# Token stage from two power tables: products on VectorE and GpSimd, sums on TensorE, turned into X by VectorE

### Which function is being tuned?

```python
def _L0_tok_ref(log_dt, inv_A_real, A_imag, B_ri, C_ri, L):
    dt = jnp.exp(log_dt)
    A = -jnp.exp(inv_A_real) + 1j * A_imag
    B = B_ri[..., 0] + 1j * B_ri[..., 1]
    C = C_ri[..., 0] + 1j * C_ri[..., 1]
    dtA = A * dt[:, None]
    dA = (1.0 + dtA / 2) / (1.0 - dtA / 2)
    C_term = C * B[None]
    log_dA = jnp.log(dA)
    V = jnp.exp(log_dA[:, :, None] * jnp.arange(L))
    K = 2.0 * jnp.einsum('chn,hnl->chl', C_term, V).real
    return K.astype(jnp.float32)
```

### What was edited?

The 256 powers of a pair become 8 x 32: a power l is 32a + j. One table, u, holds the powers 1 to 31 (and the 1) of dA; another, gs, holds 2B times the eight powers dA^(32a). Both are made once for all 128 columns, VectorE for 88 of them and GpSimd for 40. DMAs then lay the real and imaginary parts of one channel on the 128 partitions, so that a single contraction sums both. VectorE and GpSimd multiply C by the eight entries of gs, 512 elements to an instruction, five of eight instructions on VectorE, in eight blocks; for each channel TensorE multiplies a 64-wide product by the 32 powers of u, two matmuls each, 64 to a block of 32 channels, with the result spread over all eight PSUM banks. VectorE turns the sums out of PSUM straight into X with 16 transposes, the first eight of them behind the sixth block. C is loaded twice as large, in four DMAs. ScalarE only negates half of gs and issues DMAs. PSUM becomes one tensor with views in place of three.

In the diff, removed passages that stand in the kernel above are cut.

```diff
@@ -39,9 +39,8 @@
 BACK = 8
 ROWS_AHEAD = 4
 CHUNK = 1024
-S4_HP = 16
-S4_NB = P // S4_HP
-S4_DVE = 11
+S4_Q = 8
+S4_DVE = 88
 EPS = 1e-5
 
 
@@ -176,9 +175,8 @@
             sb, top = self.sb, self.top
             self.X = sb(top, "X", [P, NT, D])
             self.cst = sb(top, "cst", [P, constant_layout()[1]])
-            self.psS = top.enter_context(nc.psum_tensor("psS", [P, 4, 512], F32))
-            self.psT = top.enter_context(nc.psum_tensor("psT", [P, 2, 512], F32))
-            self.psY = top.enter_context(nc.psum_tensor("psY", [P, 2, 512], F32))
+            self.psAll = top.enter_context(nc.psum_tensor("psAll", [P, 8, 512], F32))
+            self.psS, self.psT, self.psY = self.psAll[:, 0:4], self.psAll[:, 4:6], self.psAll[:, 6:8]
 
             self.rows_in = nc.dram_tensor("rows_in", [SLOTS, D], F32, kind="Internal").ap()
             self.rows_out = nc.dram_tensor("rows_out", [SLOTS, D], F32, kind="Internal").ap()
@@ -211,6 +209,7 @@
             self.free, self.used = [], []
             self.stage_done = self.sem("stage_done")
             self.loaded = self.sem("loaded")
+            self.s4_loaded = self.sem("s4_loaded")
             self.rows_cleared = self.sem("rows_cleared")
             self.attention_loaded = self.sem("attention_loaded")
             self.scattered = self.sem("scattered", again=False)
@@ -226,16 +225,14 @@
     def memory_s4(self, s):
         sb = self.sb
         self.s4_small = sb(s, "s4_small", [P, 5, P])
-        self.s4_c = sb(s, "s4_c", [P, 2, NB, P])
-        self.s4_w = sb(s, "s4_w", [P, 8, 2, P])
         self.s4_tmp = sb(s, "s4_tmp", [P, 8, P])
-        self.s4_cb = sb(s, "s4_cb", [P, 2, 2, NB, P])
-        self.s4_prod = sb(s, "s4_prod", [P, 2, NB, P])
...
+        self.s4_sq = sb(s, "s4_sq", [P, 3, 2, P])
+        self.s4_c = sb(s, "s4_c", [P, 2, NB, 2 * P])
+        self.s4_u = sb(s, "s4_u", [P, 2, P, 32])
+        self.s4_v = sb(s, "s4_v", [P, 2 * P, 32])
+        self.s4_gs = sb(s, "s4_gs", [P, 3, P, 8])
+        self.s4_gp = sb(s, "s4_gp", [P, 2, 2 * P, 8])
+        self.s4_p = sb(s, "s4_p", [P, 2, 2, 4, S4_Q, NB, 8])
         self.s4_zero = sb(s, "s4_zero", [P, D])
 
     def memory_norm(self, s):
@@ -384,15 +381,17 @@
 
         def sp(e):
             e.dma_start(self.s4_small[:], A["s4_small"]).then_inc(self.loaded, 16)
-            e.dma_start(self.s4_c[:], A["s4_c"]).then_inc(self.loaded, 16)
             e.dma_start(self.cst[:], A["consts"]).then_inc(self.loaded, 16)
+            for r in range(2):
+                for g in range(2):
+                    e.dma_start(self.s4_c[64 * r:64 * r + 64, :, :, P * g:P * g + P], A["s4_c"][64 * g:64 * g + 64]).then_inc(self.s4_loaded, 16)
             e.wait_ge(cleared, 2)
             e.dma_start(X[0:NB, NT - 1, :], A["cls"].to_broadcast([NB, D])).then_inc(cls_loaded, 16)
 
             zero = self.s4_zero[:].unsqueeze(1)
             e.dma_start(self.rows_in.rearrange("(n p) d -> p n d", p=P),
                         zero.to_broadcast([P, SLOTS // P, D])).then_inc(self.rows_cleared, 16)
-            e.wait_ge(self.loaded, 48)
+            e.wait_ge(self.loaded, 32)
             e.wait_ge(cls_loaded, 16)
 
         def pool(e):
@@ -402,78 +401,104 @@
 
 
     def s4_tokens(self):
-        small, c, w, tmp, cb, prod = self.s4_small, self.s4_c, self.s4_w, self.s4_tmp, self.s4_cb, self.s4_prod
-        pw, v, t, kern, psS = self.s4_p, self.s4_v, self.s4_t, self.s4_k, self.psS
+        small, tmp, u, v, sq = self.s4_small, self.s4_tmp, self.s4_u, self.s4_v, self.s4_sq
+        gs, gp, c, X = self.s4_gs, self.s4_gp, self.s4_c, self.X
+        prod = self.s4_p[:].rearrange("p s m t q c a -> p (s m t q c a)").rearrange("p (m r h j) -> p m r h j", m=2, r=2, h=P)
         own_dve, own_pool = self.sem("s4_own_dve"), self.sem("s4_own_pool")
-        w_ready, zeroed = self.sem("s4_w_ready"), self.sem("s4_zeroed")
-        p_ready, p_kept = self.sem("s4_p_ready"), self.sem("s4_p_kept")
...
+        ones, w_ready, g_ready, g_negated, u_ready = (self.sem(f"s4_{n}") for n in ("ones", "w_ready", "g_ready", "g_negated", "u_ready"))
+        g_moved = self.sem("s4_g_moved")
+        v_moved = [self.sem(f"s4_v_moved{g}") for g in range(2)]
+        p_dve, p_pool, k_ready = self.sem("s4_p_dve"), self.sem("s4_p_pool"), self.sem("s4_k_ready")
+        QB = 32 // S4_Q
+        BLOCKS = 2 * QB
+        ON_POOL = ((3, 0), (3, 1), (2, 1))
+        def move_g(e, r):
+            for g in range(2):
+                e.dma_start(gp[64 * r:64 * r + 64, :, P * g:P * g + P], gs[64 * g:64 * g + 64, r:r + 2]).then_inc(g_moved, 16)
+        def move_u(e, r):
+            for g in range(2):
+                e.dma_start(v[64 * r:64 * r + 64, P * g:P * g + P], u[64 * g:64 * g + 64, r]).then_inc(v_moved[g], 16)
+        def sp(e):
+            e.wait_ge(g_ready, 2)
+            move_g(e, 0)
+            e.wait_ge(u_ready, 2)
+            move_u(e, 0)
+            e.wait_ge(self.rows_cleared, 16)
 
         def act(e):
-            e.nop().then_inc(k_moved, CREDIT)
-
...
+            e.wait_ge(g_ready, 2)
+            e.activation(gs[:, 2], gs[:, 0], ACT.Copy, scale=-1.0).then_inc(g_negated, 1)
+            e.wait_ge(g_negated, 1)
+            move_g(e, 1)
+            e.wait_ge(u_ready, 2)
+            move_u(e, 1)
+        def tables(e, own, a, z):
+            def wide(x, shape):
+                return x.to_broadcast([P, 2, z - a, shape])
+            def level(n, count):
+                t = prod[:, :, :, a:z, 0:count]
+                own.wait()
+                for m in range(2):
+                    own.did(e.tensor_tensor(t[:, m], u[:, :, a:z, 1:count + 1], wide(u[:, m:m + 1, a:z, n:n + 1], count), ALU.mult))
+                own.wait()
+                own.did(e.tensor_tensor(u[:, 0, a:z, n + 1:n + 1 + count], t[:, 0, 0], t[:, 1, 1], ALU.subtract))
+                return e.tensor_tensor(u[:, 1, a:z, n + 1:n + 1 + count], t[:, 0, 1], t[:, 1, 0], ALU.add)
+            own.did(e.tensor_scalar(gs[:, 0, a:z, 0], small[:, 0, a:z], 2.0, None, ALU.mult))
+            own.did(e.tensor_scalar(gs[:, 1, a:z, 0], small[:, 1, a:z], -2.0, None, ALU.mult))
+            for n in (1, 2, 4, 8):
+                own.did(level(n, n))
+            re, im = u[:, 0, a:z, 16], u[:, 1, a:z, 16]
+            for k in range(3):
+                own.wait()
+                own.did(e.tensor_tensor(prod[:, 0, 0, a:z, 0], re, re, ALU.mult))
+                own.did(e.tensor_tensor(prod[:, 0, 1, a:z, 0], im, im, ALU.mult))
+                own.did(e.tensor_tensor(prod[:, 1, 0, a:z, 0], re, im, ALU.mult))
+                own.wait()
+                own.did(e.tensor_tensor(sq[:, k, 0, a:z], prod[:, 0, 0, a:z, 0], prod[:, 0, 1, a:z, 0], ALU.subtract))
+                own.did(e.tensor_scalar(sq[:, k, 1, a:z], prod[:, 1, 0, a:z, 0], 2.0, None, ALU.mult))
+                re, im = sq[:, k, 0, a:z], sq[:, k, 1, a:z]
+            for k in range(3):
                 n = 1 << k
+                t = prod[:, :, :, a:z, 0:n]
                 own.wait()
-                re, im = v[:, slot, 0, a:z, 0:n], v[:, slot, 1, a:z, 0:n]
-                for m, (x, ri) in enumerate(((re, 0), (im, 1), (re, 1), (im, 0))):
-                    own.did(e.tensor_tensor(t[:, m, a:z, 0:n], x, wk(k, ri, n), ALU.mult))
+                for m in range(2):
+                    own.did(e.tensor_tensor(t[:, m], gs[:, 0:2, a:z, 0:n], wide(sq[:, k, m:m + 1, a:z].unsqueeze(3), n), ALU.mult))
                 own.wait()
-                own.did(e.tensor_tensor(v[:, slot, 0, a:z, n:2 * n], t[:, 0, a:z, 0:n], t[:, 1, a:z, 0:n], ALU.subtract))
-                last = e.tensor_tensor(v[:, slot, 1, a:z, n:2 * n], t[:, 2, a:z, 0:n], t[:, 3, a:z, 0:n], ALU.add)
...
+                own.did(e.tensor_tensor(gs[:, 0, a:z, n:2 * n], t[:, 0, 0], t[:, 1, 1], ALU.add))
+                own.did(e.tensor_tensor(gs[:, 1, a:z, n:2 * n], t[:, 0, 1], t[:, 1, 0], ALU.subtract))
+            own.wait()
+            e.nop().then_inc(g_ready, 1)
+            level(16, 15).then_inc(u_ready, 1)
+        def products(e, blk, mine, done):
+            g, k = divmod(blk, QB)
+            if blk >= 2:
+                e.wait_ge(k_ready, blk - 1)
+            for t, m in mine:
+                h = P * g + 32 * t + S4_Q * k
+                shape = [P, S4_Q, NB, 8]
+                left = c[:, m, :, h:h + S4_Q].rearrange("p c q -> p q c").unsqueeze(3).to_broadcast(shape)
+                right = gp[:, m, h:h + S4_Q].unsqueeze(2).to_broadcast(shape)
+                last = e.tensor_tensor(self.s4_p[:, blk % 2, m, t], left, right, ALU.mult)
+            last.then_inc(done, 1)
+        def products_ready(e):
+            e.wait_ge(self.s4_loaded, 64)
+            e.wait_ge(u_ready, 2)
+            e.wait_ge(g_moved, 64)
 
         def dve(e):
             own = Own(e, own_dve)
@@ -484,7 +509,7 @@
             def exponential():
 
                 x = small[:, 2:5:2]
-                k, r, q, two = (prod[:, 0, 2 * n:2 * n + 2] for n in range(4))
```

(101 more changed lines are left out.)

### What does the profiler show before the change?

How to read it: one execution, slowest core, us unless ns; L and a number is a source line. 1 busy time by engine, 2 the same in 40 slices (tenths; PEclk the granted TensorE clock), 3 DMA queues, 4 the chain that set the end, 5 groups by cost and what they waited for, 6 DMA issues and landing times.

```text
span 1800.5 us, 30954 instructions
## 1 busy us (share of the span) xinstructions
PE 1340.7 (74%) x10829; PEld 1106.1 (61%) x10829; DVE 967.5 (54%) x2008; ACT 492.4 (27%) x912; POOL 770.8 (43%) x857
## 2 busy tenths in 40 slices
PE   0011129888885499999999999869899853889980
PEld 0011119666654288889988988759444542778970
DVE  7999475445533743333333334673677446554562
ACT  0000015333330232222222222232455312333430
POOL 4888754112232273656556303460023311554534
PEclk9965559799998699999999999967799986899995
DMA  4000020000001142333233201110011111344523
GB/s 155 6 12 12 13 65 2 2 16 27 28 27 51 38 160 85 118 95 122 87 109 101 70 16 50 51 30 1 3 29 40 34 40 53 112 129 131 158 68 111
DMA packets 67508, 110.56 MB, mean 61 GB/s; under 512 B 15216, under 2 KB 49132, under 8 KB 67116
## 3 DMA queue, kind: packets, MB, share of 16 engines
q0 software_dynamic: 21248, 62.74, 11.6%
q1 hardware_dynamic: 46124, 45.95, 8.7%
HBM read 79.48 MB, written 26.81 MB: 59 GB/s over the span
## 4 chain that ended last, share of the span: by engine, by line
PE 63%; DVE 17%; issue 6%; SPq 4%; POOL 3%; DMA 3%; ACT 3%; DVEq 1%; ACTq 0%; POOLq 0%
PE psS L1550 21%; PE psY L1578 13%; DVE s_t L468 4%; PE psT L1564 4%; SPq L880 3%; PE psS L939 3%; PE psT L958 3%; PE psT L987 3%; PE psS L1012 2%; PE psS L905 2%; POOL rows_in L1646 2%; DVE rows_a L720 2%; ACT a_e L1101 1%; DVE s_v L471 1%; PE psY L919 1%
## 5 line engine op out<-in xcount | busy, mean ns | idle before, releaser
L1550 PE MATMUL psS<-w_hi,e_x 128*128 x800 | 269.0, 401 | 10.8 <-issue 10.8
L1578 PE MATMUL psY<-w_hi,e_hl 128*128 (+1 forms) x1368 | 270.0, 287 | 2.7 <-issue 1.6
L1578 PEld LDWEIGHTS psY<-w_hi,e_hl 128*128 128x128 f32 x1368 | 221.8, 192 | 5.4 <-issue 3.3
L1218 DVE TENSOR_REDUCE a_nm<-psS 128x2 f32<-128x482 f32 (+1 forms) x256 | 155.1, 670 | 78.5 <-PE psS L939 78.5
L1578 PE MATMUL psY<-w_lo,e_hl 128*128 (+1 forms) x684 | 193.9, 283 | 0.0
L1550 PEld LDWEIGHTS psS<-w_hi,e_x 128*128 128x128 f32 x800 | 151.4, 189 | 40.6 <-issue 11.5
L1726 DVE TENSOR_TENSOR e_h<-e_act,psS 128x512 f32<-128x512 f32 x114 | 78.4, 688 | 180.5 <-PE psS L1550 172.8
L606 PE MATMUL psS<-s_v,s_pb 128*32 128x128 f32 x512 | 29.1, 420 | 192.7 <-issue 102.8
L1550 PE MATMUL psS<-w_lo,e_x 128*128 x400 | 157.3, 393 | 0.0
L1676 POOL TENSOR_TENSOR w_lo<-w_stage,w_hi 128x1024 fp32r<-128x1024 f32 x64 | 153.3, 2396 | 5.4
L606 PEld LDWEIGHTS psS<-s_v,s_pb 128*32 128x32 f32 x512 | 25.2, 172 | 196.1 <-issue 105.4
(11 more groups left out here) (274 smaller groups left out, 2848.9 us busy)
## 6 DMA issues: line engine op xcount, KB each, us to landing
w_stage<-in_ffn POOLq DMA_DIRECT2D x64, 512.0 KB, 4.1
e_rows<-rows_in SPq DMA_DIRECT2D x80, 128.0 KB, 3.1
rows_out<-e_y SPq DMA_DIRECT2D x80, 128.0 KB, 2.2
a_q<-a_mt SPq DMA_DIRECT2D x512, 0.5 KB
a_R<-inv_dram POOLq DMA_DIRECT2D x64, 128.0 KB, 2.8
w_stage<-in_ffn SPq DMA_DIRECT2D x16, 512.0 KB, 4.3
rows_in<-s_zero SPq DMA_DIRECT2D x1, 5120.0 KB, 19.8
X<-s_k SPq DMA_DIRECT2D x32, 64.0 KB
```

Of the source, the lines that this page charges most:

```text
L1218: e.tensor_reduce(self.a_nm[:, s, r:8:4], SA[r].rearrange("p (i k) -> p i k", k=256)[:, :, 0:NK], AX, ALU.max, negate=True).then_inc(S["ma ...
L1550: m = e.matmul(psS[:, bank, :], x(z, dt), w_of(a, PW * j + (PW // DT) * dt + 512 * c, 512), start=k == 0, stop=k == 2 * DT + 1)
L1578: m = e.matmul(psY[:, 0, 0:D], self.e_hl[:, z, at], w_of(a, O2 + D * (4 * c + f), D), start=c == 0 and f == 0 and k == 0, stop=c == HALVES ...
```

### How fast was the old version?

| what | value |
|---|---|
| median of 3 runs | 1811.36 us (1797.62 to 1813.02) |
| the profiled execution's own time | 1802.38 us |
| its span in the trace | 1800.5 us |
| end of the token stage (first instruction of the layer norm) | 231.86 us |
| VectorE busy from 45 to 180 us | 127.4 of 135 us |
| GpSimd busy from 45 to 180 us | 119.2 of 135 us |
| TensorE busy from 45 to 180 us | 21.0 of 135 us |
| granted TensorE clock, 45 to 90 / 90 to 135 / 135 to 180 us | 1.00 / 0.62 / 0.54 |

### What happened to the run time?

New time over old: 0.9459, so faster.

The change makes the kernel faster: 1707.89 us (median of 4 runs, 1703.59 to 1722.92) against 1811.63 us (median of 4, 1797.62 to 1813.02). The ratio is 0.9459, with a 95% interval of 0.9401 to 0.9518. The profiled execution took 1703.59 us with a span of 1701.8 us; before it was 1802.38 us with 1800.5 us.

A forecast was written before the change was run, and what follows sets the result against it. VectorE and GpSimd bound the first stage; start at 19 to 24 us, tables 35 to 40, products 34, u stall 8 and end 7 put its end near 108 us, not 232, giving 1687 us (1662 to 1714).

The forecast's parts named there:

- The direction and the reason: Whole kernel: faster, chance 0.96, because arithmetic leaves the first stage's path on VectorE and GpSimd; 124 us saved of 1811.
- The sum for the first stage: Everything before the layer norm: factor, tables, products, moves and end add up to about 108 us in place of 232.
- VectorE and GpSimd set the stage: First stage: both engines are almost always busy doubling powers until 231.86 us, so they set its length.
- TensorE would hide: Products in the first stage: 64 matmuls take 3.6 us and hide behind VectorE's and GpSimd's work.
- the two instructions held beside GpSimd's large memsets: Start of the stage: without these 3.7 and 3.6 us, dA is ready at about 19 us, or 24, not 25.5.
- Tables in 35 to 40 us on either engine: Making the power tables: 49 instructions, some 21,000 elements on VectorE and 9,600 on GpSimd, 35 to 40 us.
- GpSimd's price by the element, 2.9 ns: Tables: GpSimd's 9,600 elements were costed at 2.9 ns each, against 1.44 ns an element on VectorE.
- Products in 34 us: Eight blocks: VectorE 5 x 0.74 us and GpSimd 3 x 1.2 to 1.5 us each, 34 us in all.
- A wait of 8 us for the moves of u: Moving table u by DMA, 4 MB, may stall the second block of products by some 8 us.
- Last matmuls and transposes in 7 us: End of the first stage: the last matmuls and the transposes add about 7 us.
- The rival of the forecast: First stage: products and small table instructions three times slower, moves queued behind loads; stage 240 us, kernel 1820; slower 0.02.

The follow-up runs named there:

- the four complete kernels: Kernel before (1811.63 us), changed kernel (1707.89 us), and each with GpSimd's share moved to VectorE alone (1781.26 us and 1695.77 us).

### Why was the prediction right in the total, and where its sum failed?

The forecast was 1687 us, in a range of 1662 to 1714 us; the kernel took 1707.89 us. The direction and the reason hold. The sum for the first stage, which the forecast had end at 108 us, was 29 us too short.

The main cause of the 104 us gained is that much less arithmetic goes through VectorE and GpSimd, which set the length of the first stage. The stage ended at 136.81 us in place of 231.86 us, and that is 95.05 of the 98.7 us between the spans of the two traces. Before, 128 powers of each pair were made by doubling, 96.8 thousand elements on each partition over the two engines; now two short tables and the products need 63.4 thousand. That the saved arithmetic is the cause, and not merely less interference between the engines, was shown by taking GpSimd out of both kernels: the stage then ended at 208.80 us with the old method and at 123.45 us with the new one, 85.35 us apart. On that pair, where VectorE works alone, the saving can be read off in pieces:

| piece, with VectorE alone | old method | new method |
|---|---|---|
| start, until the factor is there | 25.6 us | 25.4 us |
| squares and coefficients, until 56.0 us | 30.4 us | none |
| doubling; tables and products | 139.4 us | 40.4 + 38.8 us |
| waits for TensorE behind the moves of u | none | 9.5 us |
| first eight transposes | none | 2.7 us |
| end, with the DMA into X or with transposes | 13.4 us | 6.6 us |

So 60 us of the 85 come from the doubling that became tables and products, 30 us from the squares and coefficients, which need no stage of their own any more (what is left of them lies in the tables), and 7 us from the end; 12 us are paid back. Of the 60 us, 42 to 48 go with the 33.4 thousand elements saved, an estimate from the 1.25 ns for an element that the new method took (79.2 us) and the 1.44 ns of the old one (139.4 us); that the rest goes with fewer and longer instructions is argued, not shown.

Fewer elements are not all of it. With the first three of six doubling levels left out of the old kernel, half of the instructions but a ninth of the elements, its doubling became 41 us shorter of 185; with the last level left out, half of the elements and a sixth of the instructions, 68 us. If the two costs simply add, an estimate from these two runs gives about 60 us to instructions and 115 to elements.

Why a product has two durations: while both engines made products, GpSimd took 1.59 us for each (six in 9.52 us), and VectorE made one for each of them, at 1.64 us. With GpSimd idle VectorE took 0.61 us for a product (16 in 9.72 us). GpSimd took 1.14 us beside transposes, which read PSUM; in the old kernel, with VectorE done, it took 0.68 us for 320 elements, which is 1.09 us for 512, an estimate. So side by side the two engines finished two products in 1.6 us, and VectorE alone two in 1.2 us: they took turns more than they shared the work. The Trainium skill, page "SBUF — State Buffer", section "Who interferes with whom", says that a VectorE instruction with two SBUF inputs contends with a GpSimd instruction that reads SBUF, and calls what they share an exclusive lock, so that one of the two waits for the other. The traces agree: 1.59 us for a pair is near the sum of the two lone times, 0.61 and 1.14 us.

Point by point:

- That VectorE and GpSimd set the stage, and that TensorE would hide: right in the main. TensorE was busy for 24.4 us of the 137, and held VectorE up only behind the moves of u, 4.4 us, and at the end.
- That the two instructions held beside GpSimd's large memsets would shrink, from 3.7 and 3.6 us: right, they took 0.71 and 0.31 us. The saving went at once into a late start: the factor was there at 25.3 us, not at 19 to 24. In the chain a small load, the class row, stands behind the four loads of C on the same queue and lands at 14.8 us; the old stage had begun at 8.88 us. The order of the loads was not tried.
- Tables in 35 to 40 us on either engine: they took 47.8 us. VectorE was done with its 88 columns after 39.0 us; GpSimd with its 40 was last. VectorE alone made all 128 columns in 40.4 us, so the split cost 7 us. The step that failed is GpSimd's price by the element, 2.9 ns: beside a VectorE instruction of 2,640 elements that took 2.91 us, 80 elements took GpSimd 3.09 us, where 80 had taken it 0.55 us just before.
- Products in 34 us: this is the other step that failed, for the same reason. The term took 0.74 us for a product on VectorE from a mean of the old kernel's instructions, and 1.2 to 1.5 us on GpSimd, and counted the two shares as if they ran side by side. But a product on VectorE took 0.61 us with GpSimd idle and 1.64 us beside it; on VectorE's timeline up to 127.6 us the products fill 42.9 us.
- A wait of 8 us for the moves of u: right in size, in part by luck. VectorE waited 4.4 us for TensorE, whose u landed 17 us after it was sent; before that it had waited 4.6 us for the moved gs, which the sum did not have.
- Last matmuls and transposes in 7 us: 11.9 us, of which 2.7 us are the first eight transposes, which I had taken as hidden.

These misses are 4, 10, 9, 1 and 5 us, 29 in all. That the total still lay within the range was in part luck: with the stage as it was and nothing else the forecast would have come to 1716 us, just above the range. The total came 8 us nearer for what happened outside the stage. In the pair of traces the work behind the stage was 3.6 us shorter; over the traces of the four complete kernels, where that work is the same, it took 1565.0 to 1587.0 us, in executions whose mean granted clock was 0.907 and 0.891.

The rival of the forecast was that strided, broadcast products would run three times slower than the old kernel's rows. The mean of 1.22 us against the 0.74 us of the sum seems to point that way, but the reason is false: the shape and the layout of the operands are the same in every product, and with GpSimd idle one took 0.61 us.

### What carries over to other kernels?

Where one instruction has two durations in one shape, look at what the neighbouring engine does in the slower case before taking the mean into a sum: a busy engine may be waiting. Splitting elementwise work with two SBUF inputs between VectorE and GpSimd can lose time; here VectorE alone ended the stage 23 us earlier in the old kernel and 13 us earlier in the new one. Where powers are made by doubling, two short tables whose products an idle TensorE sums save elements, instructions and the steps around them, here 60 us of doubling and 30 us of squares and coefficients, less 12 us of new waits and transposes.

### What did the runs show that was not expected?

- The help of GpSimd was negative. A block of the old doubling took VectorE alone 17.4 us (139.4 us for eight, all 16 columns), less than the 18.1 us that it had taken for 11 columns beside GpSimd (145 us for eight, 56 to 201 us):

```profile
56.23 0.18 DVE L461 COPY s_v<-s_w 128x11 f32 x1
...
199.59 1.41 DVE L471 TENSOR_TENSOR s_v<-s_t 128x704 f32<-128x704 f32 x1
```

- GpSimd's last block of the old kernel, with VectorE done, took 15.6 us; the seven before it took 24 us each (169 us).
- With the 2 MB of C in four loads the SyncE queue was slow to issue: two of the four issues took 2.2 us each, against 0.4 us for the loads before them, and the class row came only at 14.8 us. Why is open.
